# Moving one LayerNorm tile per group, and the logit scaling of every second group, from VectorE to ScalarE in a two-pass fp32 kernel

### Which function is being tuned?

```
x: (1, 512, 512, 128) fp32
xn = (x - mean) / sqrt(var + 1e-6)                    # over the 128 channels
a = sigmoid((xn @ Wa1 + ba1) * (xn @ Wa2 + ba2))      # 16 channels, b alike
g = sigmoid(xn @ Wg + bg)                             # 128 channels
z = einsum('bikc,bkjc->bijc', a, b)
x = x + g * (ln(z, ln2_g, ln2_b) @ Wz + bz)
t = x as tokens, tn = (t - mean) / sqrt(var + 1e-5)
logits = tn @ gate_w.T + gate_b                       # 64 experts
probs = softmax(logits over the tokens); best 8 tokens of each expert
two-layer GELU network of each expert on its pooled tokens
x = t + the result, added at the chosen tokens
```

### Which lines change?

In pass 1 ScalarE applies scale and shift to the eighth tile, at the head of the step in which TensorE transposes it, and its sigmoid of the product is taken one step later, for group n - 3 and not n - 2. In pass 2 VectorE multiplies the logits in odd steps only, which are those of even groups; the logits of odd groups are made by ScalarE at the head of even steps in eight instructions, one per tile of 128x64. The chain of roots waits, before its instruction 5, for the logits of the pair that used the same buffer.

```
+ def normalise(v, pairs):                                    # ScalarE, pass 1
+     act.wait_ge(norm_ready, pairs)
+     act.sem_inc(act_gate, 1)
+     at = v % 2 * GT + GT - 1
+     A.activation(x_in[:, v % NX1, GT - 1], x_in[:, v % NX1, GT - 1], ACT.Identity,
+                  scale=norm1[:, v // 2 % 2, 0, at:at + 1], bias=norm1[:, v // 2 % 2, 1, at:at + 1]).then_inc(xn_own, 1)
  def body1(r):
      for u in range(U1):
          n = r * U1 + u
+         if valid(n):
+             normalise(u, r * (U1 // 2) + u // 2 + 1)
...
-         m, v = n - 2, (u - 2) % U1
+         m, v = n - 3, (u - 3) % U1
          if valid(m):
              act.wait_ge(prod_ready, m + 1)
-             rm = chunk_of(r, u, 2)
+             rm = chunk_of(r, u, 3)
...
+ k, w = n - 3, (u - 3) % U2                                  # ScalarE, pass 2
+ if u % 2 == 0 and valid(k):
+     act.wait_ge(l_psum, k + 1)
+     act.wait_ge(lt_psum, k)
+     act.sem_inc(act_gate, 1)
+     act.wait_ge(chain2, (r * (U2 // 2) + (u - 3) // 2 + 1) * CH2)
+     act.sem_inc(act_gate, 1)
+     for t in range(GT):
+         at = w % 2 * GT + t
+         last = A.activation(logit[:, t], psum[:, 4 + w % 2, t * E:(t + 1) * E], ACT.Copy,
+                             scale=yroot[:, w // 2 % 2, at:at + 1])
+     last.then_inc(logit_ready, 1)
...
- m, v = n - 3, u - 3                                         # VectorE, pass 1
- if valid(m):
-     dve.wait_ge(norm_ready, (r * (U1 // 2) + v // 2) + 1)
-     V.tensor_scalar(x_in[:, v % NX1, GT - 1], x_in[:, v % NX1, GT - 1],
-                     norm1[:, v // 2 % 2, 0, v % 2 * GT + GT - 1:v % 2 * GT + GT],
-                     norm1[:, v // 2 % 2, 1, v % 2 * GT + GT - 1:v % 2 * GT + GT],
-                     ALU.mult, ALU.add).then_inc(xn_own, 1)
...
- def root2_op(i, par, base):                                 # VectorE, pass 2
+ def root2_op(i, par, base, groups=0):
      st = st2[:, par]
      if i > 1:
          dve.wait_ge(chain2, base + i)
+         dve.sem_inc(dve_gate, 1)
+     if i == 5:
+         since(dve, logit_ready, groups)
          dve.sem_inc(dve_gate, 1)
...
-                     root2_op(i, cpar, cbase)
+                     root2_op(i, cpar, cbase, 2 * p - 2)
...
- if valid(k):
+ if u % 2 == 1 and valid(k):
```

### What does the profiler show before the change?

One profiled execution on the slowest core, in us unless ns is written; L12 is line 12 of the kernel. 1 busy time (PEld: TensorE's weight loads), 2 busy tenths in 40 slices (PEclk: granted clock), 3 DMA queues, 4 the chain that ended last, 5 costly groups with the idle time before them and its releaser, 6 DMA issues. The chain is left out here.

```text
span 2907.3 us, 73777 instructions
## 1 busy us (share of the span) xinstructions
PE 2459.2 (85%) x16595; PEld 2059.6 (71%) x16595; DVE 2511.9 (86%) x9891; ACT 1338.0 (46%) x3008; POOL 1836.7 (63%) x2714
## 2 busy tenths in 40 slices
PE   5999999999999977888888888888888888877716
PEld 4888888888888865776767766666767777666514
DVE  6999999999999952999899998899999999999950
ACT  3877777777777751333333333333333333333300
POOL 5988888888888854665566655555556656555420
PEclk9999999999999988999999999999999999899957
DMA  5988888888888854887778877778878878799806
GB/s 169 286 278 279 275 276 276 274 279 277 274 280 278 276 205 132 292 291 264 271 272 271 283 269 253 256 262 275 276 262 282 283 267 283 253 328 335 301 25 236
DMA packets 276382, 763.57 MB, mean 263 GB/s; under 512 B 45594, under 2 KB 78812, under 8 KB 275932
## 3 DMA queue, kind: packets, MB, share of 16 engines
q1 hardware_dynamic: 246988, 740.20, 75.8%
q10 hardware_dynamic: 28560, 19.35, 2.3%
q0 software_dynamic: 512, 0.53, 0.1%
HBM read 472.00 MB, written 287.97 MB: 261 GB/s over the span
## 5 line engine op out<-in xcount | busy, mean ns | idle before, releaser
L523 POOL TENSOR_SCALAR arena<-arena 128x128 f32<-128x128 f32 x1792 | 859.7, 493 | 198.1 <-DVE arena L826 198.1
L1307 PE MATMUL psum<-w_all,arena 128*128 128x192 f32 x4096 | 910.2, 328 | 0.1
L589 POOL TENSOR_TENSOR arena<-arena 128x512 f32<-128x512 f32 x256 | 326.1, 1274 | 614.3 <-DVE arena L997 405.9
L721 ACT ACTIVATE arena<-psum 128x1024 f32<-128x1024 f32 x256 | 262.0, 1023 | 856.2 <-PE psum L1378 846.5
L1307 PEld LDWEIGHTS psum<-w_all,arena 128*128 128x128 f32 x4096 | 627.8, 194 | 39.2 <-ACT arena L670 0.4
L1304 PE MATMUL psum<-ident,arena 128*128 128x128 f32 x2048 | 566.8, 277 | 80.3 <-ACT arena L670 57.7
L1032 DVE BATCH_NORM_STATS2 arena<-arena 128x6 f32<-128x128 f32 x2048 | 504.4, 282 | 31.8 <-POOL arena L591 27.6
L853 DVE BATCH_NORM_STATS2 arena<-arena 128x6 f32<-128x128 f32 x2048 | 506.5, 279 | 0.4 <-issue 0.3
L1378 PE MATMUL psum<-w_exp,arena 128*128 128x64 f32 x4096 | 501.1, 277 | 0.0
L1378 PEld LDWEIGHTS psum<-w_exp,arena 128*128 128x128 f32 x4096 | 495.0, 198 | 0.0
L1304 PEld LDWEIGHTS psum<-ident,arena 128*128 128x128 f32 x2048 | 288.6, 141 | 132.3 <-issue 122.0
(11 more groups left out here) (186 smaller groups left out, 3273.9 us busy)
## 6 DMA issues: line engine op xcount, KB each, us to landing
arena<-in_x_dram SPq DMA_DIRECT2D x512, 512.0 KB, 5.0
gate_dram<-arena SPq DMA_DIRECT2D x256, 512.0 KB, 5.3
arena<-gate_dram SPq DMA_DIRECT2D x256, 512.0 KB, 5.8
out_dram<-arena SPq DMA_DIRECT2D x256, 512.0 KB, 3.2
arena<-aT_dram SPq DMA_DIRECT2D x128, 256.0 KB, 5.3
aT_dram<-arena SPq DMA_DIRECT2D x64, 256.0 KB, 2.6
b_flat<-in_L_ffn_weight_dram ACTq DMA_DIRECT2D x64, 256.0 KB, 5.5
b_flat<-in_L_ffn_weight_dram SPq DMA_DIRECT2D x32, 512.0 KB, 11.0
```

Source lines behind the costliest of these rows:

```text
L523: norm = G.tensor_scalar(x_in[:, s, t], x_in[:, s, t], norm1[:, par, 0, i + t:i + t + 1], norm1[:, par, 1, i + t:i + t + 1], ALU.mult, ALU ...
L589: G.tensor_tensor(yg[:, s, 0:HT], yg[:, s, 0:HT], xg[:, s, 0:HT], ALU.add)
L1307: pr = PE.matmul(psum[:, 2 + 2 * half + t // 2, at:at + 4 * C + CZ], xT1[:, half, t * P:(t + 1) * P], w_all[:, :], start=True, stop=True)
```

### How fast was the old version?

| what | before |
|---|---|
| median of 3 runs | 2914.31 us (2913.3 to 2914.92) |
| profiled execution, its span | 2909.01 us, 2907.3 us |
| busy in the span | TensorE 85%, VectorE 86%, ScalarE 46%, GpSimd 63% |
| 200 to 980 us (pass 1, 193 steps, 4.04 us each) | TensorE 722.67, VectorE 731.78, ScalarE 574.34, GpSimd 645.57 us busy; DMA share 0.87, granted clock 1.00 |
| 1150 to 2700 us (pass 2, 247 steps, 6.28 us each) | TensorE 1344.35, VectorE 1423.17, ScalarE 535.58, GpSimd 898.19 us busy; DMA share 0.81, granted clock 0.96 |
| mean of one | L665 (128x256 on ScalarE) 383 ns; L670 (128x512) 608 ns; L726 (128x1) 196 ns; L523 on GpSimd 493 ns |

### What happened to the run time?

Change in run time: +4.0%.

The change takes 3030.66 us (median of 4 runs, 3027.43 to 3031.71) where the kernel before takes 2913.81 us: a ratio of 1.0400, interval 1.0382 to 1.0418, or 117 us more. The prediction said 2830 us.

What follows compares the result with a forecast made beforehand. The prediction took VectorE to bound both passes where the change acts. Its terms, 2914 - 51 - 45 + 5, gave 2823 us; with DMA and TensorE close behind it said 2830 us, range 2785 to 2885.

Steps and rivals of the forecast that it cites:

- the eighth tile holds VectorE for 0.36 us in an odd step: Pass 1, VectorE: half counted in even steps, mean 0.27 us a step; 0.2 us counted in 256 steps, 51 us gained.
- ScalarE has 1.04 us of waiting a step: Pass 1, ScalarE: the tile's estimated 0.27 us fits into this waiting, and the later sigmoid lets copies start sooner.
- this way to the other side: Pass 1: ScalarE's new instruction delays TensorE's copies by 0.27 us, 69 us; pass 2 keeps 40 us; 2943 us; slower 0.07.
- the statistics of an even step begin 0.25 to 0.45 us earlier: Pass 2, VectorE without the logits, limited by GpSimd's second add: 0.35 us in 128 pairs, 45 us gained.
- the extra wait: Pass 2, chain of roots: waits for logits two steps old, costing perhaps 5 us.
- ScalarE's eight pieces: Pass 2, ScalarE's logits: an estimated 0.2 us each, falling into its idle time before L721.

### Why was the prediction wrong?

The main cause of the 117 us is one that the prediction doesn't have: ScalarE's loop of pass 1 grew from 300 to 340 instructions, and from then on each of its 13 jumps back is followed by a stop of about 4 us on ScalarE; in the second of them TensorE rests for 4.27 us and then runs 5.6 us at a granted clock of 0.50. With ScalarE's pass 1 written out without the jump, and nothing else altered, the changed kernel took 2957.31 us and not 3030.66, 73 us less. With 40 instructions added to that loop in the old kernel, semaphore increments that move no work, it took 2996.11 us and not 2913.94, 82 us more. The fetches of instructions on DMA queue 14 follow: 218 in the old kernel, 267 in the changed one, 222 written out, 284 with the increments. In 12 of the 13 stops of the changed kernel ScalarE goes on 1.67 to 1.71 us behind the start of the first fetch after the jump, so the stop is most likely its wait for that fetch. The Trainium skill, in "Runtime: NRT & Kernel Launch", section "Instruction fetch mechanics", says that a taken branch whose target is not in the two pages of instructions at hand forces a fetch before execution goes on; the stops behind the jump agree with that. The same section gives most engines room for 512 instructions; here a loop of 340 stopped on ScalarE and one of 300 did not, and the measurement decides.

Point by point, with what the prediction said:

1. The prediction said that the eighth tile holds VectorE for 0.36 us in an odd step, a mean of 0.27 us, and that 51 us of this can be had. This term failed. The tile's instruction stood in a gap. In odd steps the next instruction, the first of a new chain (the small instructions that make scale and shift), must wait for the last statistics to be written. Lines of the old kernel's timeline, then of the changed one's:

```profile
503.69 0.85 DVE L853 BATCH_NORM_STATS2 arena<-arena 128x6 f32<-128x128 f32 x4
...
306.01 0.85 DVE L875 BATCH_NORM_STATS2 arena<-arena 128x6 f32<-128x128 f32 x4
307.12 0.22 DVE L825 TENSOR_TENSOR arena<-arena 128x16 f32<-128x16 f32 x1 [0.26 <-DVE arena L875]
```

From the start of the four statistics to L825 it is 1.11 us with the tile gone; before, with the tile between them, it was 1.13 us (503.69 to 504.82). In even steps the chain's last three instructions span 0.64 us where they spanned 0.77. Reading 0.36 us off two start times took for work what was a wait with work laid into it. The test: with ScalarE still doing the tile, an idle multiplication put back in VectorE's old place changed the time from 2934.98 to 2939.76 us, in spite of 212 ns in each step (the tile itself took 389).

VectorE even became slower without the tile: with ScalarE's stops out of the way its mean pair of steps lasts 8.28 us and not 8.11, and 8.18 with the place filled. One small instruction of the chain went from 180 to 336 ns and back to 186. It has two operands in SBUF, and GpSimd is scaling tiles at that moment. The Trainium skill, in "SBUF — State Buffer", section "Who interferes with whom", says that such a VectorE instruction contends with a GpSimd one that reads SBUF, and that the second to issue blocks. The 336 ns fit that, but GpSimd is scaling tiles at that moment in the old kernel too, where the instruction takes 180 ns; so the lock could be the reason only by where in GpSimd's tile the instruction falls, which was not tried.

2. It said that ScalarE has 1.04 us of waiting a step to put the tile in, which costs it 0.27 us. The tile takes 502 ns, and idle time on ScalarE was the wrong question. The tile stands at the head of the step behind four copies and the sigmoid of the step before, and TensorE's second half can't start without it. With the jump already gone, making the tile one step earlier took the time from 2957.31 to 2934.98 us, so its place cost 22 us. The prediction named this way to the other side, a delay of TensorE by ScalarE's head of step, and priced it at 69 us; it is real, a third of that, and not the main thing.

3. It said that without the logits the statistics of an even step begin 0.25 to 0.45 us earlier, worth 45 us, less 5 us for the extra wait. Pass 2 of the change alone took 2926.23 us, 12 us more than before. Two terms were mis-sized. The gain: the statistics wait for GpSimd's second add, and GpSimd comes to it late, because in the odd steps it has other work to do in between, a sum or a normalisation of the other stage. The groups of the statistics, before and after, and the timeline of the changed kernel:

```profile
L1032 DVE BATCH_NORM_STATS2 arena<-arena 128x6 f32<-128x128 f32 x2048 | 504.4, 282 | 31.8 <-POOL arena L591 27.6
...
L1050 DVE BATCH_NORM_STATS2 arena<-arena 128x6 f32<-128x128 f32 x2048 | 505.9, 283 | 77.4 <-POOL arena L591 75.7
...
1907.44 0.78 POOL L550 TENSOR_TENSOR arena<-arena 128x256 f32<-128x256 f32 x1
...
1908.18 1.26 POOL L589 TENSOR_TENSOR arena<-arena 128x512 f32<-128x512 f32 x1
...
1909.41 1.26 POOL L591 TENSOR_TENSOR arena<-arena 128x512 f32<-128x512 f32 x1
...
1910.71 0.29 DVE L1050 BATCH_NORM_STATS2 arena<-arena 128x6 f32<-128x128 f32 x1 [0.96 <-POOL arena L591]
```

VectorE is through with its maxima at 1909.74 us and waits 0.96 us; GpSimd was at L550, a sum of another stage, until 1908.2, and only then began its two adds. More than half of the 0.67 us that left VectorE, 86 us in 128 pairs, turned into a wait: over pass 2 its waiting for L591 went from 27.6 to 75.7 us. The cost: the added wait lies in the chain that runs between GpSimd's sum and the next gate product, and a delay there can hold up the product. Without it pass 2 alone took 2899.73 us. So the wait costs 26 us and not 5, and the moved scaling gains 16 us and not 45, although ScalarE's eight pieces last 0.33 us each and not 0.2. (With the wait the runs lay between 2916.8 and 2929.6 us, so the 26 is good to several us.)

The parts, 73 us for the jump, 22 for the place of the tile and 12 for pass 2, leave about 10 of the 117 us. How these last two divide is not secured. In its own profile the pass 2 of the changed kernel is only 4.3 us longer than the old one, while pass 1 without the jump and with the tile a step early still is 21.8 us longer (first gate product at 1171.0 us and not at 1149.2); VectorE's longer pairs of steps, 0.17 us in each of 128, come to that. What remains open is at what length of a loop the stops begin, and whether its position in memory matters: on ScalarE only 300 and 340 instructions were run. VectorE's loop, 547 instructions in the old kernel, already stopped for 0.94 to 1.24 us behind each of its 13 jumps back, 13.9 us in all; a sign of the same kind thus stood in the old trace.

### What carries over to other kernels?

Before work is moved to an engine with idle time, count the instructions of its loop as well as its microseconds: a stop at the jump back shows as a wait of several us once a round, and the view may name a releaser that only happens to lie near. An instruction that stands between two dependent ones, or ahead of a wait, is worth what the next instruction's start gains, not its duration; put an idle one back in its place to price it. And look for what waits for the moved piece (here half of TensorE's step) and for what the freed engine waits for next (here GpSimd) before counting the gain.

### What did the runs show of the hardware?

A rest of 4.27 us on TensorE was followed by 5.6 us at a granted clock of 0.50: the step of the stop is 3.9 us longer than a usual one, and the step behind it still 1.7 us. A semaphore wait and an increment that showed 0.1 us of idle time each time cost 26 us in 128 pairs of steps, 0.2 us each, on a chain of small dependent instructions. 40 instructions that do nothing, in the loop of an engine with 1.04 us of idle time a step, cost 82 us by the stops at its jump. ScalarE went on 1.67 to 1.71 us behind the start of the first fetch after a jump, in 12 of 13 stops. And VectorE, with a loop of 547 instructions, lost 13.9 us at its 13 jumps back already in the kernel before.
